# Routed experts: other stages' transfers moved to later tiles, four places for transposed rows, and products without a reader between stages

**Trace summary.** One profiled execution on the slowest core, in us unless ns is written; L12 is line 12 of the kernel. 1 busy time (PEld: TensorE's weight loads), 2 busy tenths in 40 slices (PEclk: granted clock), 3 DMA queues, 4 the chain that ended last, 5 costly groups with the idle time before them and its releaser, 6 DMA issues. The chain is left out here.

```text
span 1992.6 us, 45518 instructions
## 1 busy us (share of the span) xinstructions
PE 1945.4 (98%) x18076; PEld 1147.0 (58%) x18076; DVE 1110.8 (56%) x2361; ACT 814.2 (41%) x1701; POOL 140.0 (7%) x144
## 2 busy tenths in 40 slices
PE   8999979999999999999999999999999999999997
PEld 6999944444444444444444444444455555888886
DVE  5666656644896645111111147555655664788887
ACT  4444445422121434343333345322333332566665
POOL 0000000000000000111111111111111110000000
PEclk8999989999999999999999999999999999999999
DMA  7033337765352533989898865532323343101111
GB/s 298 14 127 138 126 139 212 204 174 140 109 181 92 173 105 119 231 202 200 207 206 201 191 200 180 159 90 90 96 82 89 97 120 134 45 3 44 42 42 45
DMA packets 281902, 266.36 MB, mean 134 GB/s; under 512 B 225991, under 2 KB 233293, under 8 KB 275086
## 3 DMA queue, kind: packets, MB, share of 16 engines
q1 hardware_dynamic: 270942, 228.73, 39.5%
q0 software_dynamic: 10800, 35.40, 6.8%
HBM read 153.70 MB, written 56.36 MB: 105 GB/s over the span
## 5 line engine op out<-in xcount | busy, mean ns | idle before, releaser
L1070 PE MATMUL sh_p<-xh,arena 128*128 128x512 f16 x2048 | 610.5, 380 | 10.0 <-DVE xl L1329 8.5
L1070 PE MATMUL sh_p<-xl,arena 128*128 128x512 f16 x1024 | 388.8, 380 | 0.0
L1070 PEld LDWEIGHTS sh_p<-xh,arena 128*128 128x128 f16 x2048 | 200.4, 98 | 253.2 <-issue 11.8
L1085 PE MATMUL p<-sh_h_hi,arena 128*128 128x512 f16 x1024 | 304.5, 379 | 0.0
L1851 DVE SCALAR_TENSOR_TENSOR ro_hs<-ro_h,fac,ro_hs 128x512 f16<-128x512 f32 x71 | 53.4, 752 | 305.3 <-ACT ro_hs L1837 283.2
L1241 ACT CAST sh_h_hi<-sh_half_h 128x512 f16<-128x512 f32 x128 | 79.0, 617 | 348.0 <-DVE sh_half_h L1616 345.4
L1794 PE MATMUL ro_pf<-arena,xres 128*128 x852 | 197.0, 381 | 7.9 <-DMA xres<-xl 5.6
L1235 ACT ACTIVATE sh_sig<-sh_p,fac 128x512 f32<-128x512 f32 x128 | 87.8, 686 | 267.7 <-PE sh_p L1070 267.6
L1794 PE MATMUL ro_py<-arena,ro_ht 128*128 x852 | 195.3, 379 | 0.4 <-DMA ro_ht<-ro_hs 0.4
L1085 PE MATMUL p<-sh_h_lo,arena 128*128 128x512 f16 x512 | 194.0, 379 | 0.0
L1070 PEld LDWEIGHTS sh_p<-xl,arena 128*128 128x128 f16 x1024 | 100.3, 98 | 121.3 <-issue 0.8
(11 more groups left out here) (279 smaller groups left out, 3006.1 us busy)
## 6 DMA issues: line engine op xcount, KB each, us to landing
stage<-in_shared_w SPq DMA_DIRECT2D x29, 768.0 KB, 5.2
routed_rows<-xres SPq DMA_DIRECT2D x71, 256.0 KB
stage<-in_norms_r SPq DMA_DIRECT2D x16, 1024.0 KB, 4.9
stage<-in_routed_w SPq DMA_DIRECT2D x16, 1024.0 KB, 4.9
stage<-in_norms SPq DMA_DIRECT2D x14, 1024.0 KB, 5.0
arena<-x SPq DMA_DIRECT2D x12, 1024.0 KB, 6.0
rnn_xs<-in_x SPq DMA_DIRECT2D x8, 1024.0 KB, 18.8
x<-xres SPq DMA_DIRECT2D x16, 512.0 KB, 2.6
```

The lines of the kernel that those rows point to most:

```text
L1070: mm = nc.tensor.matmul(p1[u % P1][:], arena[:, w:w + P], x[slot(gl)][:, :, k, :], start=(j == 0), stop=(j == 3 * KD - 1))
L1085: mm = nc.tensor.matmul(p2[m][:], arena[:, w:w + P], h[n % 2][:], start=(i == 0 and j == 0), stop=(i == HID - 1 and j == 2))
```

**Old kernel.**

- time, median of 3 runs: 1991.88 us (1990.07 to 1993.37)
- the profiled execution: 1994.38 us, span 1992.6 us
- TensorE (PE) busy: 1945.4 us, 98% of the span
- VectorE / ScalarE busy: 1110.8 / 814.2 us
- first shared stage, first product: 276.51 us after the span's start
- routed stage, first product: 789.47 us
- routed stage, products of `first` and `second`: 852 each

**Task.**

```python
x = x + L0(x, cond)    # Haar levels, gated by cond
x = x + L1(x, cond)    # h = tanh(x_t @ Wx + b + h @ Wh), step by step
# L2: two shared experts, and the best 2 of 8 routed ones
for e in range(2):
    h = silu(x @ s_w1[e].T) * (x @ s_w3[e].T)
    shared_out += h @ s_w2[e].T
s = sigmoid(concat(x, t) @ W_router.T)       # top 2 of s + bias give the gates
for e in range(8):
    h = gelu(x @ r_w1[e].T)
    routed_out += h @ r_w2[e].T * gates_full[:, e:e + 1]
x = x + (shared_out / 2 + routed_out) / 4
x = x + L3(cond, x)    # h = tanh(h * (1 - alpha) + sigmoid(h @ Wh.T + x_t @ Wz.T + b) * x_t)
```

**Patch.** In the routed stage, the two loads of shared weights (for the stage after) move from ahead of the first tile to tiles 24 and 32; the store of the last shared group moves from tile 0 to tile 6, the load of the next group from tile 2 to tile 8, and its splitting from tiles 8 to 11 to tiles 16 to 19. `xt` has four places instead of two, the new ones behind the weights in the two staging buffers, and the transposes of tiles 2 and 3 are issued ahead of the loop. Products whose results nobody reads are added on TensorE: 7 and 4 around the convergence check of the first recurrence, 20 at the start of the first shared stage and 5 at its end. In the first recurrence the comparison of the check moves ahead of the last addition and of a copy on VectorE.

```diff
@@ -349,8 +349,12 @@
                         for m in range(KD):
                             bulk((r - 1) * CHUNKS + WARM, 0, m, False)
                     full_chunks(pe, r, chunk)
+                    if gate:
+                        idle_products(nc, pg[0][:], wr_hi[:, 0, 0:P], wr_hi[:, 1, :], 7)
                     pe.wait_ge(check, (r - 1) * CHECK_LINKS + 2)
                     nc.tensor.matmul(pm[0:1, 0:P], mx[:, 0:1], ident[:], start=True, stop=True).then_inc(check_row, 1)
+                    if gate:
+                        idle_products(nc, pg[0][:], wr_hi[:, 0, 0:P], wr_hi[:, 1, :], 4)
 
                 over_rounds(pe, warm_round, full_round)
 
@@ -554,6 +558,11 @@
                     for k in range(KD):
                         scale_x(SKIP, k)
 
+                def compare(r):
+                    dve.wait_ge(check_row, r)
+                    tied(nc.vector.tensor_reduce(mx[0:1, 3:4], pm[0:1, 0:P], AX.X, ALU.max))
+                    tied(nc.vector.tensor_scalar(running[:], mx[0:1, 3:4], TOL, None, ALU.is_gt))
+
                 def largest(c, j):
                     nc.vector.tensor_reduce(xmax[:, bass.ds(c, 1), j:j + 1].rearrange("p o j -> p (o j)"), quarter(c, j), AX.X, ALU.max,
                                             apply_absolute_value=True)
@@ -582,6 +591,8 @@
                                 dve.wait_ge(h32_ready, (fine + 1) * parts + h + 1)
                                 dve.wait_ge(hi_ready, (s + 1) * parts + h + 1)
                                 nc.vector.tensor_tensor(h_lo[:, part, BATCH:], hist[p][:, part, cols], h_hi[:, part, BATCH:], ALU.subtract).then_inc(lo_ready, 1)
+                        if gate and is_end(c, o) and j == CHUNK_STEPS - 1:
+                            compare(turn[0])
                         if leaky:
                             dve.wait_ge(hi_ready, (s + 2) * parts)
                             nc.vector.tensor_tensor(hd[:, :, BATCH:], h_hi[:, :, BATCH:] if rough else hist[p][:, :, cols],
@@ -657,9 +668,8 @@
                     turn[:] = [r, 0]
                     full_chunks(dve, r, chunk)
                     nc.vector.tensor_copy(e_prev[:], hist[1][:, :, CW - LANES:CW - BATCH])
-                    dve.wait_ge(check_row, r)
-                    tied(nc.vector.tensor_reduce(mx[0:1, 3:4], pm[0:1, 0:P], AX.X, ALU.max))
-                    tied(nc.vector.tensor_scalar(running[:], mx[0:1, 3:4], TOL, None, ALU.is_gt))
+                    if not gate:
+                        compare(r)
 
                 over_rounds(dve, warm_round, full_round)
 
@@ -1133,6 +1143,7 @@
                     mm.then_inc(pre_ready, 1)
 
                 if first_part:
+                    idle_products(nc, px[:, 0:P], keep["ident16"][:], keep["ident16"][:], 20)
                     pe.wait_ge(zeroed, 1)
                 for n in range(ITEMS):
                     first(n)
@@ -1168,6 +1179,9 @@
                     if n:
                         second(n - 1)
                 second(ITEMS - 1)
+                if first_part:
+                    pe.wait_ge(listed, 1)
+                    idle_products(nc, px[:], keep["ident16"][:], h_hi[0][:], 5)
 
             @block.scalar
             def _(act):
@@ -1695,6 +1709,12 @@
                                                          ).then_inc(y_in[number % 2], 16)
 
 
+def idle_products(nc, out, w, x, count):
+
+    for _ in range(count):
+        nc.tensor.matmul(out, w, x, start=True, stop=True)
+
+
 def add_shared(nc, keep, part, slot):
 
     for m in range(KD):
@@ -1712,8 +1732,10 @@
 
 def turned_x(keep):
 
+
     both = keep["xres"][0][:, 0].rearrange("p k n -> p (k n)").bitcast(F16)
-    return [both[:, i * 2 * D:(i + 1) * 2 * D] for i in range(2)]
+    behind = [s[:, TILE:MATRIX].bitcast(F16) for s in keep["stage"]]
+    return [both[:, i * 2 * D:(i + 1) * 2 * D] for i in range(2)] + behind
 
 
 def routed_part(nc, src, keep, x_in, x_out, dram):
@@ -1721,7 +1743,8 @@
     arena, ident16, fac = keep["arena"], keep["ident16"], keep["fac"]
     experts = arena[:, RBASE:ARENA].rearrange("p (e n) -> p e n", e=EXPERTS)
     RING = ROWS_RING
-    SPLIT_AT, LAG = 8, 2
+    X_AT, SPLIT_AT, LEAD_AT, LAG = 6, 16, [24, 32], 2
+    assert len(LEAD_AT) == LEAD
     y = [keep["xres"][0][:, 1, 2 * j:2 * j + 2, :].rearrange("p k n -> p (k n)") for j in range(2)]
     scl, xres, xh, xl = keep["scl"], keep["xres"][1], keep["xh"][1], keep["xl"][1]
     with ExitStack() as ctx:
@@ -1729,7 +1752,8 @@
         sem = lambda n: ctx.enter_context(nc.semaphore(f"ro_{n}"))
         psum = lambda n, s, d=F32: ctx.enter_context(nc.psum_tensor(f"ro_{n}", s, d))
         rows = [row_ring(keep, t) for t in range(RING)]
-        xt = turned_x(keep)
+        xt, XT = turned_x(keep), 4
+        assert XT == RING
         h = [sb(f"h{i}", [P, D])[:] for i in range(2)]
         hs = [sb(f"hs{i}", [P, 2 * D], F16) for i in range(2)]
         ht = [sb(f"ht{i}", [P, 2 * D], F16) for i in range(2)]
@@ -1744,7 +1768,7 @@
             @block.gpsimd
             def _(pool):
                 for t in range(RING, SLOT_TILES):
-                    pool.wait_ge(xt_in[t % 2], 16 * ((t - RING) // 2 + 1))
+                    pool.wait_ge(xt_in[t % XT], 16 * ((t - RING) // XT + 1))
                     nc.gpsimd.indirect_dma_start(rows[t % RING], None, dram["xt"], bass.IndirectOffsetOnAxis(ap=keep["token_of"][:, t:t + 1], axis=0)
                                                  ).then_inc(rows_in[t % RING], 16)
 
@@ -1752,9 +1776,9 @@
             def _(sp):
                 def turn_x(t):
                     sp.wait_ge(rows_in[t % RING], 16 * (t // RING + 1))
-                    if t >= 2:
-                        sp.wait_ge(f_done, t - 1)
-                    sp.dma_start_transpose(xt[t % 2].rearrange("p (q n) -> p q n", n=P), rows[t % RING]).then_inc(xt_in[t % 2], 16)
+                    if t >= XT:
+                        sp.wait_ge(f_done, t - XT + 1)
+                    sp.dma_start_transpose(xt[t % XT].rearrange("p (q n) -> p q n", n=P), rows[t % RING]).then_inc(xt_in[t % XT], 16)
 
                 def turn_h(t):
                     sp.wait_ge(hs_ready, t + 1)
@@ -1766,17 +1790,20 @@
                     sp.wait_ge(y_ready, t + 1)
                     sp.dma_start(dram["y"][t * P:(t + 1) * P, :], y[t % 2]).then_inc(stored[t % 2], 16)
 
-                for q in range(LEAD):
-                    sp.dma_start(keep["stage"][q][:, 0:TILE], src["shared_w"][q + 1]).then_inc(stage_in, 16)
+                for t in range(2, XT):
+                    turn_x(t)
                 for t in range(SLOT_TILES):
-                    if t + 2 < SLOT_TILES:
-                        turn_x(t + 2)
+                    if t + XT < SLOT_TILES:
+                        turn_x(t + XT)
                     turn_h(t)
-                    if t == 0:
+                    if t == X_AT:
                         store_last(sp, keep, 0, x_out)
                     if t >= LAG:
                         store(t - LAG)
-                    if t == 2:
+                    if t in LEAD_AT:
+                        q = LEAD_AT.index(t)
+                        sp.dma_start(keep["stage"][q][:, 0:TILE], src["shared_w"][q + 1]).then_inc(stage_in, 16)
+                    if t == X_AT + 2:
                         for b in range(2):
                             sp.wait_ge(keep["stored"][b], 16 * (PART_GROUPS // 2))
                         c = 2 * ORDER[1][0]
@@ -1798,10 +1825,10 @@
                     return mm
 
                 def first(t, e):
-                    pe.wait_ge(xt_in[t % 2], 16 * (t // 2 + 1))
+                    pe.wait_ge(xt_in[t % XT], 16 * (t // XT + 1))
                     if t >= 2:
                         pe.wait_ge(g_done, t - 1)
-                    product(pf[t % 2][:], xt[t % 2], e, 0).then_inc(f_done, 1)
+                    product(pf[t % 2][:], xt[t % XT], e, 0).then_inc(f_done, 1)
 
                 def second(t, e):
                     pe.wait_ge(ht_in[t % 2], 16 * (t // 2 + 1))
@@ -1880,7 +1907,7 @@
                 "lk_scale": sm("lk_scale", [P, 1]), "lk_inv": sm("lk_inv", [P, 1]), "lk_mx": sm("lk_mx", [P, 6]),
                 "lk_px": sm("lk_px", [P, 1]), "lk_wx": sm("lk_wx", [P, 1]), "lk_diag": sm("lk_diag", [2, 3]),
                 "p2": [ctx.enter_context(nc.psum_tensor(f"p2_{i}", [P, GW], F32)) for i in range(KD)], "p2_free": [sem(f"p2_free{i}") for i in range(2)],
-                "xt_in": [sem(f"xt_in{i}") for i in range(2)], "y_stored": [sem(f"y_stored{i}") for i in range(2)],
+                "xt_in": [sem(f"xt_in{i}") for i in range(4)], "y_stored": [sem(f"y_stored{i}") for i in range(2)],
                 "stored": [sem(f"stored{i}") for i in range(2)], "rows_in": [sem(f"rows_in{i}") for i in range(ROWS_RING)],
                 "lk_loaded": [sem(f"lk_loaded{i}") for i in range(CHUNKS // 2)]}
         keep["scan"] = {**next_scan(nc, keep, base), "last_sum": lambda: add_shared(nc, keep, 1, PART_GROUPS % 2),
```

**After the run.** About level: a run takes 0.15% less time than it did.

The changed kernel takes 1989.81 us (median of 21 runs, 1984.97 to 1993.71), the kernel before 1992.78 us (1990.07 to 1994.80): a ratio of 0.9985, 95% interval 0.9979 to 0.9991, so 3.0 us (1.8 to 4.2) faster. The forecast was 1985.0 us, between 1982.0 and 1989.5. The profiled execution took 1989.81 us with a span of 1988.0. The changed kernel's runs also scatter more: their standard deviation is 3.0 us against 0.9.

The account below looks back on a forecast made before the run. TensorE, busy for 98% of the span, was taken to bound the kernel. The sum was 1991.9 - 7.3 + 1.3 - 1.0 = 1984.9 us, predicted as 1985 us, between 1982 and 1989.5.

Parts of the forecast that it names:

- Two waits for transposed rows: Routed stage's start: TensorE's two waits for transposed rows, 5.6 us, go once the transposes of tiles 2 and 3 issue first.
- The fall of TensorE's clock behind them: Routed stage's start, after the second wait: twelve products take 4.45 us instead of 2.75; this 1.70 us loss should go.
- About 1.3 us would be left at this start: Routed stage's start: cost kept for the first transposed hidden rows in the same queue and the moved store and load.
- with nothing ahead of them: Routed stage's start: transposes of tiles 2 and 3 issue at once, no loads or store before them, ending 7.3 us of loss.
- The first shared stage's start: Between 275 and 280: twenty small products in the wait before let the clock rise earlier, gaining 1.0 of about 1.75 us.
- The other side: Tiles 6 to 8: moved store and load delay hidden rows, costing 7 to 11 us, about 1993 to 1995; slower 0.04.

**Why the prediction was wrong.**

The forecast was 7 us of gain, 1985.0 us; measured were 3.0 us (1.8 to 4.2), 1989.81 us. Three executions of the changed kernel were traced, of 1989.81, 1988.86 and 1988.01 us; where three numbers stand together, they are of these. Point by point:

- *Two waits for transposed rows, 5.6 us, would go.* Right. No trace of the changed kernel has a wait for them; tile 2's product follows tile 1's without a gap.
- *The fall of TensorE's clock behind them, 1.7 us, would go as well.* Wrong. In all three traces of the changed kernel the clock falls at the stage's start all the same: twelve products take 4.45, 4.30 and 4.45 us there, and 2.75 at full clock.
- *About 1.3 us would be left at this start, for the first transposed hidden rows and the moved transfers.* **This is the step that failed, and the main cause of the small gain.** TensorE now waits 2.42, 4.21 and 2.72 us for the transposed hidden rows of tile 0, the operand of its second product. With the clock's fall behind it (1.70, 1.55, 1.70 us) the start still loses 4.1, 5.8 and 4.4 us of the 7.3 us before (5.6 + 1.7). By this the routed stage should be 3.2, 1.5 and 2.9 us shorter; it was 3.0, 1.4 and 2.7 (377.56 us before, 374.54, 376.20 and 374.89 after), not the forecast's 6.0. Another trace shows the size of the forecast where the start goes as forecast: with the moved store and load in four pieces each, which alters nothing at the start, TensorE happened to wait 1.01 us there and kept its clock, and the routed stage took 371.14 us, 6.4 less than before.
- *Why these rows are late.* After the first products of tiles 0, 1 and 2 comes the second product of tile 0; at full clock TensorE reaches it 7.9 us after the stage begins (the product of tile 2 starts at 793.45 and takes 2.75, the stage's first product starts at 788.26). The hidden rows exist at 5.0 us (the split on VectorE ends at 793.29) and need a transpose, which went out at 6.1 us in the first trace and landed 4.2 to 6.0 us after its issue in the three. They landed 10.2, 12.0 and 10.5 us after the beginning. Even with the 2.6 us that the quickest of these transposes took they would have landed at about 8.7 us (an estimate from these numbers), 0.8 us late. The trace of before told it: there they landed about 9.0 us after the beginning, also later than 7.9, and only the wait of 2.92 us for tile 2 hid it; they were needed at 10.9, so at most 1.9 us of that wait could be won while they landed no sooner. Taking the waits away uncovered the next one instead of closing the gap.
- *Issuing transposes "with nothing ahead of them".* The queue was cleared of the two loads, but the DMA engines were not: their share is 1.15 and 1.05 in the two halves of 790 to 800 (0.92 and 1.15 before), from gathers and transposes that now run further ahead. With the hidden rows' transpose issued ahead of the next tile's, it went out 1.0 us sooner, but landed only 5.3 us after its issue, and TensorE still waited 2.57 us. The Trainium skill, "DMA: Bandwidth & Descriptors", section "Queues, rings and completion order", says that the transfers which one engine issues share a ring on each of the same 16 DMA engines and are taken in ring order. The traces agree: a transpose of hidden rows landed in 2.6 us at the quickest and, with both 768 KB loads moved to the tiles of the store and the load, in 11.7 us when it was issued 7.9 us after one of them and 2.1 us after the 1 MB load.
- *The first shared stage's start, 1.0 us.* Right in kind, too small. From the product of the convergence check to the routed stage's first product it is 1.2, 2.2 and 1.7 us less in the three traces, and with the idle products and the moved comparison alone 2.6 us less (the whole kernel 2.7 us faster, interval 0.4 to 4.0). Of the 1.2, 2.2 and 1.7 us, 0.7, 1.0 and 0.5 are that the shared stage starts sooner after the check; no run tells the moved comparison from the idle products there. This hid a part of the miss. Both stretches together give 4.3, 3.5 and 4.4 us, more than the measured 3.0 and twice beyond its interval: the one trace of the kernel before is of an execution of 1994.38 us, 1.6 above the median, and ten of the changed kernel's 21 runs are slower than any that was traced.
- *The other side: the moved 1 MB store and 1 MB load would make hidden rows late in tiles 6 to 8*, for 1993 to 1995 us (its own 7 to 11 us on 1984.9 give 1992 to 1996). It did not happen in the three traces, but it came close: the least slack of the hidden rows in tiles 7 to 12, the time from their landing to their product, fell from 4.1 us to 0.8, 0.6 and 1.5. With the two loads of 768 KB moved to the same tiles, TensorE waited 4.66 us at tile 9, twelve products took 5.30 us, and the kernel took 1994.10 us. With the store and the load cut into four pieces each the slack was 3.2 us or more and the kernel took 1987.96 us, but this cannot be told from 1989.81 by its interval (0.9972 to 0.9990 against 0.9979 to 0.9991).

What stays open: ten of the changed kernel's 21 runs are above 1990.5 us, and none of the three traces is of such a run. Whether those lose more at the start, where the three traces already differ by 1.6 us, or at the tiles with the thin slack, was not seen. A part of the scatter lies ahead of both: over all traces the check's product comes between 265.67 and 267.89 us, and up to the last 2 us before it the code is the same in all of them. Nor was it settled whether the five products ahead of the routed stage help: without them the kernel took 1987.82 us, within the uncertainty. In the two traces without them TensorE waited 1.1 and 1.6 us for the first hidden rows and its clock did not fall behind that; in the seven with them and the routed part it waited 1.0 to 4.2 us, and the clock fell in five.

**What to carry to other kernels.**

Before a wait is booked as a gain, look for the next operand that the engine needs behind it and take the time when that one lands: the gain is at most the time from that landing to its use, 1.9 us here for a wait of 2.92 us. At a pipeline's start that landing comes after the full length of the chain through the other engines and one transfer, however deep the buffers ahead of it are. And a short wait that remains can still cost the clock, so the price of a wait that shrinks need not shrink with it.

**What the runs showed of the hardware.**

The length of a wait alone does not say whether TensorE's clock falls to the lower of its two levels (1.2 of 2.4 GHz). Behind waits of 2.42 and 2.72 us it fell; in the kernel with the routed part and, of the added products, only the five ahead of the routed stage it did not, behind a longer one:

```profile
798.12 2.76 PE L1813 MATMUL ro_py<-arena,ro_ht 128*128 x12 [2.94 <-DMA ro_ht<-ro_hs]
```

The Trainium skill, "TensorE: Matmul & The Clock Gate", section "What's actually happening", says that the activity monitor's phase is not tied to the kernel's start, so that the same kernel shows a different number of slow matmuls from run to run. The traces agree that the place varies, the number hardly: in the three of the changed kernel, the first of the twelve matmuls behind the wait for the first hidden rows to take over 0.5 us, where 0.38 is usual, was the fourth, the first and the fifth, and eight, seven and eight took that long.
